# Delta-rule layer: filler matmuls on a constant ahead of four kinds of waits on TensorE

## The diff under test

Filler matmuls (128x128 by 128x512, bf16, on a tile of ones) are put ahead of waits of TensorE: 8 ahead of every second turn's wait in the projection's tail (48 a head), 10 ahead of each of the first two groups of the inversion's first step (20 a head), 2 in every step of the scan (16 a head), and 4 at six places of the output (24 a head). In the projection's tail the wait for the copied bank now comes first.

```diff
                 for i, (kind, g) in enumerate(turns):
-                    if g % 2 == 0:
-                        pe.wait_ge(s[kind], g // 2 + 1)
                     if i >= 4:
                         pe.wait_ge(s["copied"], i - 3)
+                    if g % 2 == 0:
+                        keep_going(c, pe, tp[:, i % 4, :], 8)
+                        pe.wait_ge(s[kind], g // 2 + 1)
...
                             if n == 0:
+                                if r == 0:
+                                    keep_going(c, pe, ps[:, g, 0, :], 10)
                                 pe.wait_ge(s["gs"], 2 * r + g + 1)
...
                     if n >= 2:
                         pe.wait_ge(s["o_out"], n - 1)
+                    keep_going(c, pe, op[:, n % 2, :], 2)
                     for b in range(B):
...
                     if g >= 1:
+                        if g <= 2:
+                            keep_going(c, pe, ps[:, 2 * g - 2, :], 4)
                         pe.wait_ge(s["oT"], g)
                         for pr in (2 * g - 2, 2 * g - 1):
                             if pr >= 4:
+                                keep_going(c, pe, tp[:, 0, :], 4)
                                 pe.wait_ge(s["added"], pr - 3)
```

## The program it belongs to

```python
q = l2norm(silu(h @ Wq).reshape(b, s, H, DK))
k = l2norm(silu(h @ Wk).reshape(b, s, H, DK))
v = silu(h @ Wv).reshape(b, s, H, DV)
beta = sigmoid(h @ Wb)
g = -exp(A_log) * softplus(h @ Wa + dt_bias)
alpha = exp(g)
def step(Sst, inp):
    q_t, k_t, v_t, a_t, b_t = inp
    Sst = Sst * a_t[..., None, None]
    kv = einsum('bhd,bhde->bhe', k_t, Sst)
    delta = (v_t - kv) * b_t[..., None]
    Sst = Sst + einsum('bhd,bhe->bhde', k_t, delta)
    o_t = einsum('bhd,bhde->bhe', q_t, Sst) * scale
    return (Sst, o_t)
_, o = lax.scan(step, S0, (qs, ks_, vs, als, bts))
gate = (h @ Wg).reshape(b, s, H, DV)
o = rms_norm(o) * o_norm_w * silu(gate)
return o.reshape(b, s, H * DV) @ Wo
```

## Baseline

| | |
|---|---|
| the profiled execution's own time | 6722.84 us |
| its span | 6721.1 us |
| instructions | 72352 |
| busy: PE, VectorE, ScalarE | 78%, 54%, 32% |
| first to last projection matmul of the 8 heads | 3384.6 to 4778.9 us |
| one head's projection begins, its next begins | 3579.76, 3774.07 us |
| granted clock 3580 to 3585, 3615 to 3625 us | 0.50, 0.66 |
| granted clock 3630 to 3635, 3640 to 3645 us | 0.66, 0.66 |
| granted clock 3690 to 3695, 3730 to 3735 us | 0.50, 0.77 |
| granted clock 3740 to 3760, 3760 to 3770 us | 1.00, 0.84 and 0.82 |

### Its profile

The page is one execution under the profiler, slowest core; times in us unless marked ns, Lnnn a source line. Parts: engine busy times, 40 slices in busy tenths (PEclk is TensorE's granted clock), DMA queues, the critical chain, the costliest instruction groups (busy, mean ns, idle before and its releaser), DMA issues. The chain is left out here.

```text
span 6721.1 us, 72352 instructions
## 1 busy us (share of the span) xinstructions
PE 5229.7 (78%) x24464; PEld 3070.2 (46%) x24464; DVE 3609.0 (54%) x5841; ACT 2128.0 (32%) x3091; POOL 1015.4 (15%) x762
## 2 busy tenths in 40 slices
PE   6777877857784487679877878788787778787999
PEld 3333332234453233245566666676664333244665
DVE  4656648833336749755555555555544555553112
ACT  3444448910621310022222222222213444531111
POOL 2110100012001124352211111111101111032001
PEclk8999989978996799899988999899899999998999
DMA  1000000031000000000000000000000000001220
GB/s 36 7 4 7 4 7 1 0 119 51 6 5 15 23 17 0 6 9 31 0 11 5 5 5 1 5 5 5 5 13 13 4 4 2 2 11 66 99 90 19
DMA packets 79859, 120.42 MB, mean 18 GB/s; under 512 B 13310, under 2 KB 61770, under 8 KB 78344
## 3 DMA queue, kind: packets, MB, share of 16 engines
q1 hardware_dynamic: 75016, 108.86, 4.8%
q0 software_dynamic: 4608, 8.44, 0.4%
HBM read 101.77 MB, written 19.66 MB: 18 GB/s over the span
## 5 line engine op out<-in xcount | busy, mean ns | idle before, releaser
L677 DVE TENSOR_REDUCE l3x_s_negmax<-l3x_s_ps 128x1 f32<-128x1024 f32 x256 | 304.3, 1220 | 129.7 <-PE l3x_s_ps L482 129.6
L1085 PE MATMUL l0x_rho<-l0x_z,l0x_sel 128*77 128x512 f32 x616 | 302.7, 615 | 75.5 <-DVE l0x_z L1049 67.7
L677 DVE TENSOR_REDUCE l0a_negmax<-l0a_ps 128x1 f32<-128x1024 f32 x256 | 304.2, 1219 | 91.7 <-PE l0a_ps L482 90.3
L1020 ACT ACTIVATE l0x_h<-l0x_feT,l0x_txb 128x1024 f32 x308 | 330.8, 1138 | 20.8 <-DVE l0x_z L1049 19.2
L647 ACT ACTIVATE l3x_s_pt<-l3x_s_ps 128x1024 f32<-128x1024 f32 x256 | 247.2, 1023 | 129.8 <-PE l3x_s_ps L542 129.4
L2866 PE MATMUL l3a_p_ps<-l3a_wsb,xT 128*128 128x512 f32 x512 | 239.6, 632 | 47.6 <-issue 39.5
L482 PE MATMUL l0a_ps<-l0a_part,l0a_qm 128*128 128x512 bf16 x512 | 171.9, 421 | 128.0 <-DVE l0a_negmax L677 75.0
L482 PE MATMUL l3x_s_ps<-l3x_s_part,l3x_s_qm 128*128 128x512 bf16 x512 | 167.5, 411 | 114.9 <-DVE l3x_s_negmax L677 63.3
L3077 POOL TENSOR_TENSOR l3a_i_Lm<-l3a_i_LT,l3a_masks 128x512 f32<-128x512 f32 x96 | 125.5, 1307 | 724.9 <-PE l3a_i_ps L2999 370.2
L2335 DVE TENSOR_TENSOR_SCAN l2a_r_M<-l2a_r_dl,l2a_r_kv 128x1024 f32<-128x1024 f32 x64 | 213.7, 3339 | 5.8
L1085 PEld LDWEIGHTS l0x_rho<-l0x_z,l0x_sel 128*77 128x77 f32 x616 | 79.7, 149 | 297.3 <-DVE l0x_z L1049 207.8
(11 more groups left out here) (891 smaller groups left out, 11920.4 us busy)
## 6 DMA issues: line engine op xcount, KB each, us to landing
l0f_w<-in_l0f_W SPq DMA_DIRECT2D x16, 512.0 KB, 8.8
l3f_w<-in_l3f_g SPq DMA_DIRECT2D x8, 1024.0 KB, 5.0
l3f_w<-in_l3f_u SPq DMA_DIRECT2D x8, 1024.0 KB, 7.1
l3f_w<-in_l3f_d SPq DMA_DIRECT2D x8, 1024.0 KB, 5.9
l3a_wsb<-in_l3a_w SPq DMA_DIRECT2D x9, 512.0 KB, 3.6
l0a_w<-in_l0a_wqk SPq DMA_DIRECT2D x8, 512.0 KB, 3.5
l0f_e_xr<-rows_in SPq DMA_DIRECT2D x5, 512.0 KB, 4.8
rows_out<-l0f_e_er SPq DMA_DIRECT2D x5, 512.0 KB, 3.2
```

The lines of the kernel that those rows point to most:

```text
L677: dve.tensor_reduce(negmax[:, m // HC, m % HC, :], ps[:, bank:bank + 2, :], AX.XY, ALU.max, negate=True).then_inc(s["mx_done"], 1)
L1020: last = act.activation(h[:, t % 2, k, :], feT[:, k, bass.ds(bi * S, S)], ACT.Tanh, bias=txb[:, k, bass.ds(bi * S2 + t, 1)])
L1085: last = pe.matmul(rho[0:S2, hf, :], sel[:, S2 - 1 - t:2 * S2 - 1 - t], z[:, t % 2, hf * 512:(hf + 1) * 512], start=(t == 0), stop=(t == S ...
```

## Expected

What lengthens TensorE's path in a stage was taken to lengthen the program. The four places sum to +7 to +13 us a head, likeliest 9.5, times 8 heads +76 us: 6792 us, 8 in 10 between 6750 and 6828.

## On the chip

Slower: a run takes 1.5% more time than it did.

The changed kernel takes 6820.44 us (median of 4 runs, 6805.82 to 6830.23) beside 6721.22 us before (4 runs, 6716.52 to 6726.07). The ratio is 1.0146, with a 95% interval of 1.0125 to 1.0166: some 99 us slower. The profiled executions have spans of 6828.4 and 6721.1 us. Three lines of the page after: the span, the engines' busy time, and the granted clock in 40 slices.

What follows compares the result with a forecast made beforehand.

Steps and rivals of the forecast that it cites:

- Scan: Each step's two fillers lie on TensorE's path: 8 x 0.43, with cold first steps 3.5 to 4.2 us a head, nothing back.
- Projection's tail: First 16 fillers hidden, third batch ends 0.5 or 2.2 us late, three more 1.7 us each: net +2.5 to +4.2 a head.
- The warm transposes: In the projection's tail, transposes that run warm give about 2.5 us back.
- Output: Eight fillers delay transposes and square root about 1.3 us, sixteen make TensorE slower than VectorE's additions: +1.5 to +3 us a head.
- Inversion: Twenty fillers cost 4.3 us, some hidden behind the barrier's end, first products faster: net -0.5 to +1.5 us a head.
- the first products' double speed: At the inversion's start, the first products, cold before (two passes in 1.91 us), run at double speed.
- Filler's price: One 512-column filler, 412 ns mostly cold where it stands before the change, was estimated at half, 0.21 us, when warm.
- The way to the other side: Clock held through tail, inversion's first three steps and output, scan fillers hidden: 8 x (4 - 10.8), about 6665 us; faster 0.07.
- The 1.8 us for a cold start: Time given back at each of six cold starts a head if the fillers hold the clock.

## Review

### Why the prediction held in sign and range, and missed the inversion

The prediction was 6792 us (6750 to 6828), slower with a chance of 0.88, because fillers stand in TensorE's program order also where no wait is open. The kernel took 6820.44 us. The sign and the mechanism held, and the time lies in the range, near its upper end: a head was forecast to lose 7 to 13 us, likeliest 9.5, and lost 12.4 by the program's 99 us and 13.45 in the profiled executions. Three of the four places came out about as forecast; the inversion did not.

The main cause of the slowdown is that streaming time. With the same 108 fillers a head at a quarter of the columns, the loss fell from 99 to 40 us; and the four places, each put in alone, cost 0.44% (scan), 0.28% (inversion), 0.48% (projection's tail) and 0.29% (output), together 1.49% beside 1.46% for the whole. A lower clock is not the main cause: the mean granted clock rose from 0.911 to 0.916. It had a part in one place: the inversion's first ten fillers ran at about half clock in six of the eight heads, which cost 1.7 us in each (4.01 us at 0.57, against 2.32 at 1.00).

- **Scan, forecast +3.5 to +4.2 us a head: +3.4, about as forecast.** A step went from 2.21 to 2.64 us, by the 0.43 us of its two fillers. TensorE had no idle time ahead of the state product except in the first step, and it was at full clock already but for the start (before, the granted clock was 0.54 to 0.60 over the first step of a head, 0.89 to 1.00 over the second and 1.00 from the third on), so there was next to nothing to win. With this place alone the scan took 24.96 instead of 21.48 us.
- **Projection's tail, forecast +2.5 to +4.2: +3.5.** The first two batches of eight were hidden in a 7 us wait, the third was gated by the first copy and ended 1.4 us late, and three more stood between transposes with nothing awaited. The warm transposes gave back about what was forecast: from the first late transpose to the last the tail took 9.7 us against 7.1, so 2.6 more, where three batches stream 5.2. That the stage fell in the range owes something to luck. The terms that the forecast lists, 0.5 to 2.2 us late, three batches of 1.7 and 2.5 given back, add up to +3.1 to +4.8 and not to +2.5 to +4.2. The tail itself lost 4.0 us, and the forecast left out that the projection's own products would gain: 29.6 us a head instead of 30.0, and 29.5 with only the output's fillers.
- **Output, forecast +1.5 to +3: +2.2.** The square root's activation came 9.3 us behind the first transpose instead of 7.9, and the sixteen fillers between the last pairs kept TensorE behind VectorE's additions.
- **Inversion, forecast -0.5 to +1.5: +4.1. This step failed.** It hid part of the fillers behind the barrier and booked the first products' double speed as a gain. Little was hidden: the operand that TensorE awaits is there 0.7 us after the stage begins, while the first ten fillers took 3.8 us before the products could start, 3.1 us late. They ran at about half clock (0.57) in six of the eight heads, behind 1.95 us of idle time; in a kernel with only the inversion's fillers they ran at full clock (1.00) in six, behind the same idle time, and the stage was 2.6 us longer instead of 4.1. The second ten had no wait under them at all: without them the inversion was 2.9 us shorter. The gain was mis-sized. The forecast read the cold start off one row of one head, whose other group ran warm. Over six heads of the kernel before, three started warm (granted clock 0.90 to 0.95) and took 103.7 us, three started cold (0.50 to 0.79) and took 105.8 to 106.5. Nor is all the speed passed on: TensorE then waits for VectorE. With only the tail's fillers every head's first products ran warm and the inversion still took 104.76 us against 104.84 on the mean. In one head VectorE began 0.8 us earlier and lost it again, as two of its operations, 0.69 us alone, took 1.6 beside GpSimd's. In the full change such an operation took 1.78 us and ended a wait of 3.09 us, behind which TensorE went on at half clock (0.54 over the next 4.24 us).
- **Filler's price, estimated at 0.21 us warm: the number is right, the way to it was luck.** Ten took 2.16 us from start to start of what follows. But the forecast halved a row's mean of 412 ns because it took those fillers for mostly cold, and they were not: 20 of the 24 ran at a granted clock of 1.00, 19 of them in 379 ns, which is also the mean of the full change's warm fillers in the output, four of which took 0.86 us from start to start. A row's duration (379 ns) overlaps the next one, which starts 216 ns behind it, so it is not the price.
- **The way to the other side, 6665 us:** it wanted a clock kept over six starts and fillers hidden in the scan's latency. The second was shown false by the kernel with the scan's fillers alone (the scan took 24.96 us instead of 21.48). Of the first, the output did run warmer (a product took 382 ns at 1.00 instead of 447 at 0.83), but the inversion's third step still began at half clock in all eight heads (2.08 us at 0.50). The 1.8 us for a cold start was the author's estimate; measured in the inversion's first ten fillers it is 1.7 us.

What is left open: which batches of the tail would pay alone (the two hidden ones were not tried without the others), why the inversion's first batch ran at about half clock in some heads and not in others, and why the second batch costs 0.7 us more than it streams.

### What to carry to other kernels

The fillers that cost nothing here were the tail's first sixteen, inside a wait of 7.16 us; the two in a step of the scan, with no wait open under them, cost 0.43 us. Ask of each one which row's idle time it fills, and leave it out where that row shows none. Count a faster product as a gain only as far as the engines behind it pass it on: in the inversion's first steps TensorE waited for VectorE (3.12 us ahead of the third), and the warm start left the stage's mean where it was (104.76 us against 104.84). Read a cold start off all turns of a loop and not off one: half of the heads started warm already. And do not take a higher mean clock for a faster kernel: with the fillers it rose from 0.911 to 0.916, and the program lost 99 us.

### What was not expected of the hardware

After the same 1.95 us of idle time the same ten fillers took 4.0 us in six heads of the full change and 2.32 us in two (the granted clock was 0.54 over 3.75 us of one cold batch, and 1.00 over the warm ones), and with the inversion's fillers alone 3.9 to 4.0 us in two heads and 2.32 us in six; and with the tail's fillers alone TensorE came out of 2.70 us of idle time at full clock (1.00, in all eight heads), where before it was 0.50 to 0.95. So the length of one gap did not tell the clock behind it. VectorE's product of two tiles, 0.69 us alone, took up to 1.80 us where it began while GpSimd's mask product of about 1.3 us ran; where the two fell together shifted with TensorE's speed, and in the head shown it took back the 0.8 us which that speed gave. A filler of 128 columns was no quarter of one of 512: two of them made a step of the scan 0.17 us longer (2.38 against 2.21), 0.09 us each where 0.05 us would be a quarter of 0.21. The two held their place for 0.11 us, and the output passes behind them took the other 0.06 us.
